# Token logits folded by a matmul, phase steps behind the first mixing, and loads of x issued by ScalarE

### What does this kernel compute?

```python
dtA = A * dt[:, None]
Ct = Cc * (jnp.exp(dtA) - 1.0) / A
K = 2.0 * jnp.einsum('hn,hnl->hl', Ct, jnp.exp(dtA[:, :, None] * jnp.arange(L))).real
y = irfft(rfft(x, 2 * L) * rfft(K, 2 * L))[..., :L] + x * D[:, None]
flat = (y * mask[:, None, :]).reshape(B * S, H)          # rows of 1024 values
logits = jnp.einsum('th,eh->te', flat, router_weight) + router_bias   # 64 experts
scores = jax.nn.softmax(logits, axis=-1)
topk_w, topk_idx = jax.lax.top_k(scores, 8)
w_sum = topk_w.sum(axis=-1, keepdims=True)
out = x + flat * w_sum + w_dense @ expert_bias
```

### What was edited?

- The two halves of the token logits are summed by TensorE: a matmul with `fold` (two 64 x 64 identities, one above the other) takes the place of the transpose, and VectorE's reduction into `token` goes. VectorE and ScalarE read the token logits from PSUM.
- Phase steps 2 to 4 (once in four groups) stand behind `mix(g - 2, k - 2, 0)` instead of ahead of the top-8 work, and GpSimd's residual of that group waits for them.
- The loads of `x_rev` (into `us`) and `x` (into `xs`) are issued by ScalarE, on its own DMA queue.

```diff
+            nc.gpsimd.tensor_tensor(fold[:, :], ident[:, 0:E], ident[:, E:P], ALU.add).then_inc(fold_made, 1)
...
             def tokens(g):
+                if isinstance(g, int) and g == 0:
+                    pe.wait_ge(fold_made, 1)
                 pe.wait_ge(logit_t_ready, g + 1)
                 for j in range(2):
-                    ins = nc.tensor.transpose(token_p[:, j * P:(j + 1) * P], logit_t[:, j * B:(j + 1) * B],
-                                              ident[:, :])
+                    ins = nc.tensor.matmul(token_p[:, j, :], logit_t[:, j * B:(j + 1) * B], fold[:, :], start=True,
+                                           stop=True)
...
-            def add_logits(g):
-
+            def top(g):
+
+                dve.wait_ge(mask_ready, 1 + NC)
                 dve.wait_ge(token_mm, g + 1)
+                for j in range(2):
+                    nc.vector.max(top8[:, j, :], token_p[:, j, :]).then_inc(max_step, 1)
+                dve.wait_ge(max_step, 3 * g + 2)
                 if not (isinstance(g, int) and g == 0):
                     dve.wait_ge(exp_done, g)
-                nc.vector.tensor_reduce(token[:, :, :], token_p.rearrange("p (j t e) -> p j e t", j=2, t=2), AXIS.X,
-                                        ALU.add).then_inc(token_ready, 1)
...
@@ VectorE, group
-                if tables_next and k == 1:
-                    reduce_phases(it + 1, 0, HB, *steady, steps=(2, 3, 4))
                 if there(g - 1):
-                    add_logits(g - 1)
                     top(g - 1)
...
                 if there(g - 2):
                     mix(g - 2, k - 2, 0)
+                if tables_next and k == 1:
+                    reduce_phases(it + 1, 0, HB, *steady, steps=(2, 3, 4))
...
@@ GpSimd, group
+                if k == 1 and there(g + UNROLL - k):
+
+                    pool.wait_ge(tab_dve, STEPS * it + STEPS + 5)
...
@@ ScalarE
+            def load_u(g, it, k):
+
+                if first_too(g - 2, k):
+                    act.wait_ge(s_ready[0], count(0, it, k))
+                act.wait_ge(u_lo_ready, g - 1)
+                if paired(g - 2):
+                    act.wait_ge(s_ready[1], g - 2)
+                nc.scalar.dma_start(us[k % 2][:, :, :, :], x_rev[g]).then_inc(u_loaded[k % 2], 16)
+
+            def load_x(g, k):
+                if not (isinstance(g, int) and g < 2):
+                    act.wait_ge(final, 2 * g - 2)
+                nc.scalar.dma_start(xs[k % 2][:, :, :, :], x[g]).then_inc(x_loaded[k % 2], 16)
...
                     ins.then_inc(exp_done, 1)
+                if there(g + 2):
+                    load_u(g + 2, it, k)
                 if paired(g):
                     copy_middle(g, it, k, 1)
                 if there(g - 1):
                     scale_weights(g - 1)
                 if paired(g + 1):
                     split_pairs(g + 1, it, k + 1, 1)
+                if there(g - 1):
+                    load_x(g - 1, (k - 1) % UNROLL)
...
@@ SyncE, group: the load of us between load_first and load_second, and the load of xs behind load_second, are taken out
```

More of the change, by code:

```diff
@@ L114, in build @@
         logit_t = sb("logit_t", [P, 2 * B])
-        token = sb("token", [P, 2, E])
+        fold = sb("fold", [P, E])
         top8 = sb("top8", [P, 2, TOP])
@@ L163, in build @@
         weight_p = bank_t[:, 256:512]
-        token_p = bank_t[:, 0:256]
+        token_p = bank_t[:, 0:128].rearrange("p (j e) -> p j e", j=2)
         wsum_p = bank_s[:, 0:256]
@@ L218, in build @@
         token_mm = sem("token_mm")
-        token_ready = sem("token_ready")
+        fold_made = sem("fold_made")
         max_step = sem("max_step")
@@ L339, in group @@
                     load_first(g + 1, it, k + 1)
[L340 to L347, removed]
                 if there(g + 1):
                     load_second(g + 1, k + 1)
-                if there(g - 1):
-                    sp.dma_start(xs[(k - 1) % 2][:, :, :, :], x[g - 1]).then_inc(x_loaded[(k - 1) % 2], 16)
             run(sp, group, G + 2)
@@ L594, in group @@
                     act.wait_ge(max_step, 3 * g)
+                    act.wait_ge(drop_done, g)
                     for j in range(2):
-                        ins = nc.scalar.activation(escore[:, j, :], token[:, j, :], ACT.Exp,
+                        ins = nc.scalar.activation(escore[:, j, :], token_p[:, j, :], ACT.Exp,
                                                    bias=neg_max[:, j:j + 1], accum_out=esum[:, j:j + 1])
                     ins.then_inc(exp_done, 1)
+                if there(g + 2):
+                    load_u(g + 2, it, k)
                 if paired(g):
@@ L628, in last_scores @@
                 act.wait_ge(max_step, 3 * (G - 1) + 2 * j + 2)
-                nc.scalar.activation(escore[:, j, :], token[:, j, :], ACT.Exp, bias=neg_max[:, j:j + 1],
+                act.wait_ge(drop_done, G + j)
+                nc.scalar.activation(escore[:, j, :], last_logit_p[j][:, 0:E], ACT.Exp, bias=neg_max[:, j:j + 1],
                                      accum_out=esum[:, j:j + 1]).then_inc(exp_done, 1)
@@ L636, in last_weights @@
                   .then_inc(weight_hi_ready, 1)
+            load_x(G - 1, UNROLL - 1)
             act.wait_ge(weight_mm, G - 1)
@@ L895, in top @@
                     ins = nc.vector.match_replace(out=dropped[:, j, :], in_to_replace=top8[:, j, :],
-                                                  in_values=token[:, j, :], imm_value=LOWEST)
+                                                  in_values=token_p[:, j, :], imm_value=LOWEST)
                 ins.then_inc(drop_done, 1)
@@ L930, in mix, with last_top @@
                   .then_inc(mixed, 1)
-            def last_add_logits(j):
+            def last_top(j):
+                dve.wait_ge(mask_ready, 1 + NC)
                 dve.wait_ge(token_mm, G + j)
+                nc.vector.max(top8[:, j, :], last_logit_p[j][:, 0:E]).then_inc(max_step, 1)
+                dve.wait_ge(max_step, 3 * (G - 1) + 2 * j + 1)
                 if j == 0:
                     dve.wait_ge(exp_done, G - 1)
[L937 to L945, removed]
                 nc.vector.tensor_scalar(neg_max[:, j:j + 1], top8[:, j, 0:1], -1.0, None, ALU.mult, ALU.bypass)\
@@ L948, in last_top @@
                 nc.vector.match_replace(out=dropped[:, j, :], in_to_replace=top8[:, j, :],
-                                        in_values=token[:, j, :], imm_value=LOWEST).then_inc(drop_done, 1)
+                                        in_values=last_logit_p[j][:, 0:E], imm_value=LOWEST).then_inc(drop_done, 1)
             def last_weigh(j):
@@ L1067, in _ @@
             scale(G - 3, UNROLL - 3, 1)
-            add_logits(G - 2)
             top(G - 2)
@@ L1076, in _ @@
             mix(G - 2, UNROLL - 2, 0)
-            last_add_logits(0)
             last_top(0)
@@ L1084, in _ @@
             last_scale(0, 0, NC)
-            last_add_logits(1)
             last_top(1)
@@ L1195, in logits @@
                 if not (isinstance(g, int) and g == 0):
-                    pe.wait_ge(token_ready, g)
+                    pe.wait_ge(exp_done, g)
+                    pe.wait_ge(drop_done, g)
                     pe.wait_ge(weight_t_ready, g)
@@ L1314, in last_tokens @@
                 pe.wait_ge(logit_t_ready, G + j)
-                nc.tensor.transpose(last_logit_p[j], logit_t[:, j * B:(j + 1) * B], ident[:, :])\
-                  .then_inc(token_mm, 1)
+                nc.tensor.matmul(last_logit_p[j][:, 0:E], logit_t[:, j * B:(j + 1) * B], fold[:, :], start=True,
+                                 stop=True).then_inc(token_mm, 1)
             def last_weights(j):
                 pe.wait_ge(weights_ready, G + j)
-                pe.wait_ge(token_ready, G + j)
                 nc.tensor.transpose(last_weight_p[j], weight2[:, j, :, :].rearrange("p t e -> p (t e)"), ident[:, :])\
```

### What does the profiler show before the change?

The page is one execution under the profiler, slowest core; times in us unless marked ns, Lnnn a source line. Parts: engine busy times, 40 slices in busy tenths (PEclk is TensorE's granted clock), DMA queues, the critical chain, the costliest instruction groups (busy, mean ns, idle before and its releaser), DMA issues.

```text
span 604.7 us, 11497 instructions
## 1 busy us (share of the span) xinstructions
PE 559.9 (93%) x3675; PEld 485.3 (80%) x3675; DVE 492.3 (81%) x955; ACT 270.4 (45%) x631; POOL 239.1 (40%) x142
## 2 busy tenths in 40 slices
PE   0599999989998999989999899989999799999995
PEld 0377888879887888878888789878888788888884
DVE  7886887888789888888878888898877888867775
ACT  4165533554364723754345643646236543323110
POOL 3401145543451446332455444533464324333333
PEclk9989999999999999989999999999999899999999
DMA  6278799999999999999999999998998999999953
GB/s 223 71 239 283 264 365 344 382 334 312 351 338 353 343 386 357 332 343 339 350 326 388 345 339 333 340 343 298 390 337 295 342 341 355 345 393 351 337 189 139
DMA packets 85353, 194.02 MB, mean 321 GB/s; under 512 B 9172, under 2 KB 56276, under 8 KB 73172
## 3 DMA queue, kind: packets, MB, share of 16 engines
q1 hardware_dynamic: 85332, 193.75, 91.3%
HBM read 159.00 MB, written 34.73 MB: 320 GB/s over the span
## 4 chain that ended last, share of the span: by engine, by line
PE 71%; DVE 16%; DMA 6%; issue 4%; ACT 2%; SPq 1%; DVEq 0%; ACTq 0%
PE y L1159 32%; PE y L1148 16%; PE bank_t L1201 7%; PE bias_p L1244 5%; PE bias_p L1246 4%; DMA us<-in_x_rev 3%; DVE ph_int L681 2%; DVE u_lo L844 2%; DMA filters<-k_parts 2%; PE bank_s L1113 2%; DVE zs L929 2%; PE bank_t L1220 1%; PE bank_s L1231 1%; PE bank_t L1210 1%; DVE ph L685 1%
## 5 line engine op out<-in xcount | busy, mean ns | idle before, releaser
L400 POOL TENSOR_TENSOR zs<-zs,xs 128x1024 f32<-128x1024 f32 x62 | 148.5, 2395 | 257.0 <-DVE zs L929 141.2
L1159 PE MATMUL y<-u_hi,toe_g 128*128 128x512 f32 x480 | 121.6, 326 | 0.1
L1148 PE MATMUL y<-u_hi,toe 128*128 128x512 f32 (+3 forms) x408 | 111.0, 347 | 2.4 <-DMA toe<-filters 2.4
L410 POOL TENSOR_TENSOR pairs<-us 128x512 f32<-128x512 f32 x45 | 66.3, 1476 | 80.1 <-DVE s_lo L851 43.4
L844 DVE TENSOR_TENSOR u_lo<-us,u_hi 128x2048 fp32r<-128x2048 f32 x32 | 79.9, 2497 | 15.7 <-ACT u_hi L493 15.7
L1159 PEld LDWEIGHTS y<-u_hi,toe_g 128*128 128x128 f32 x480 | 87.5, 193 | 5.5 <-issue 0.3
L493 ACT ACTIVATE u_hi<-us 128x2048 fp32r<-128x2048 f32 x32 | 61.3, 1915 | 48.9 <-DMA us<-in_x_rev 28.9
L929 DVE TENSOR_TENSOR zs<-zs,bias_p 128x1024 f32<-128x1024 f32 x62 | 75.3, 1214 | 5.6 <-PE bias_p L1246 5.5
L1148 PEld LDWEIGHTS y<-u_hi,toe 128*128 128x128 f32 x408 | 72.2, 191 | 8.9 <-DMA toe<-filters 3.3
L1159 PE MATMUL y<-u_lo,toe_g 128*128 128x512 f32 x240 | 78.6, 328 | 0.0
L920 DVE TENSOR_TENSOR zs<-zs,bank_s 128x1024 f32<-128x1024 f32 x62 | 75.1, 1212 | 0.5 <-PE bank_s L1231 0.5
(11 more groups left out here) (163 smaller groups left out, 1054.2 us busy)
## 6 DMA issues: line engine op xcount, KB each, us to landing
us<-in_x_rev SPq DMA_DIRECT2D x32, 1024.0 KB, 9.6
toe_g<-filters SPq DMA_DIRECT2D x32, 1024.0 KB, 11.8
xs<-in_x SPq DMA_DIRECT2D x32, 1024.0 KB, 10.2
toe<-filters SPq DMA_DIRECT2D x31, 1024.0 KB, 7.7
out_dram<-zs SPq DMA_DIRECT2D x31, 1024.0 KB, 8.1
toe_f<-filters SPq DMA_DIRECT2D x60, 256.0 KB, 9.6
toe_e<-filters SPq DMA_DIRECT2D x30, 256.0 KB, 5.1
filters<-k_parts SPq DMA_DIRECT2D x32, 34.0 KB
```

What stands on the lines that cost most here:

```text
L400: nc.gpsimd.tensor_tensor(zs[k % 4][:, cs, :, :], zs[k % 4][:, cs, :, :], xs[k % 2][:, cs, :, :], ALU.add).then_inc(final, 1)
L410: nc.gpsimd.tensor_tensor(pairs[j][:, :, :], us[k % 2][:, 0::2, j, :], us[k % 2][:, 1::2, j, :], ALU.add).then_inc(s_ready[j], 1)
L1148: ins = nc.tensor.matmul(y[j][:, lo:hi, :], tiles[k % 2][:, part, d * P:(d + 1) * P], u[:, lo - d:hi - d, j, :], start=(n == 0), stop=(n = ...
L1159: ins = nc.tensor.matmul(into[:, d:HALF, :], tile(part, d), moving[:, 0:HALF - d, :], start=first and n == 0, stop=n == len(work) - 1, ski ...
```

### How long did it take before?

| quantity | before |
|---|---|
| time, median of 3 runs | 603.31 us (603.18 to 604.92) |
| time of the profiled execution | 606.62 us |
| span of the profiled execution | 604.7 us |
| TensorE matmul busy | 559.9 us (93%) |
| VectorE busy | 492.3 us (81%) |
| ScalarE busy | 270.4 us (45%) |
| GpSimd busy | 239.1 us (40%) |
| DMA | 194.02 MB, mean 321 GB/s |
| mean granted TensorE clock | 0.989 of full speed |

### What was predicted before the run?

TensorE was taken to bound the kernel between head and tail, except for the mixing wait once in four groups. Terms: 603.3 - 10.9 (mixing wait) + 1 (given back) + 3.7 (fold) - 1 (tail) = 596.1 us; range 591 to 604.

### What happened to the run time?

Slower: a run takes 0.55% more time than it did.

| quantity | before | after |
|---|---|---|
| time, median of 20 runs each | 603.40 us (602.47 to 606.99) | 607.11 us (604.34 to 610.81) |
| ratio after / before | | 1.0055, 95% interval 1.0039 to 1.0072 |
| time of the profiled execution | 606.62 us | 605.96 us |
| span of the profiled execution | 604.7 us | 604.2 us |
| TensorE matmul busy | 559.9 us | 565.7 us |

The change made the kernel 0.55% slower. So the traces are compared group by group, where the repeated parts are alike, and the sizes are taken from the timed runs.

A forecast was written before the change was run, and what follows sets the result against it.

The forecast's parts named there:

- the steady groups as bound by TensorE: Between head and tail, nearly every steady stretch of the chain of waits was taken to be matmul on TensorE.
- the phase steps once in four groups as the exception: Once in four groups, phase steps hold VectorE 3.5 us ahead of the first mixing, which the expert mix's second half awaits.
- all 10.9 us of TensorE's wait for the first mixing: Six waits in groups where VectorE reduces phases, 2.3 us at most; moving the steps behind the mixing was to gain 10.9 us.
- The fold's cost on TensorE: Token logits: a matmul replacing two transposes was to cost 0.12 us more, 31 times, 3.7 us in all.
- The loads on ScalarE's queue: Two load issues of about 0.4 us a group were to fit into ScalarE, 45% busy, and move the time little.
- strongest way to the other side: Steady groups: two queues make Toeplitz tiles late, half a microsecond in 30 groups; with the fold about 608 us; slower 0.15.
- The tail: After the loop, two reductions of 0.29 us leave a serial path; 1 us gained with their hand-overs.
- 1 given back: VectorE stays nearly full in the phase-step group, 16.69 of 18 us busy; about 1 us lost again over the run.

### Why was the prediction wrong?

The prediction was 596 us, with 603.3 us before; measured were 607.11 us and 603.40 us.

**Where the kernel is bound.** The prediction took the steady groups as bound by TensorE, with the phase steps once in four groups as the exception. For the kernel before this held: with 0.875 MB of 1 MB left out of one load per group (the load of `x` for the residual, so the output is not the reference's), 27 of the 30 groups between head and tail kept their length to 0.03 us, and the kernel got only 4.1 us faster (604.83 to 600.78 us). What it missed is how near the next limit was: the DMA engines had a share of 0.99 at 346 GB/s from 250 to 390 us, although TensorE waited for no transfer between head and tail (its 2.4 us were in the first 30 us).

**The step that failed: all 10.9 us of TensorE's wait for the first mixing counted as gained, once the phase steps stand behind it.** The wait did go (2.4 us left in the whole change). With the steps moved alone the kernel took 0.9979 of before (0.9948 to 1.0010), that is 1.3 us (0.0021 x 606.97), not told apart from nothing, where 10 were expected. As soon as TensorE went faster, the load of `us`, which stands behind a filter's write and its read in one queue, came later than ScalarE wanted it: 65.6 us of waiting in place of 28.9 us, and VectorE and TensorE waited behind it. With most of the load of `x` left out the same move was worth 11.1 us (600.78 to 589.70 us), and no other wait took it. So the wait and its size were read rightly; the step taken without a reason was that nothing else would bind once it was gone. The transfers, at a DMA share of 0.98 to 1.00, took nearly all of it. The prediction saw that share, but set it only against the second queue.

**The fold's cost on TensorE.** Summing the two halves of the token logits by a matmul was forecast as 0.12 us a group, 3.7 us in all, from the rows of the filter matmul (0.34 us) and of two transposes (0.22 us). Every group without idle time grew by 0.21 us, 6.5 us in 31 groups. The chain's 0.22 us for two transposes was not what they added: the next matmul started 0.13 us after the first of them, against 0.36 us after the first of the fold's.

**A term that was missing: the table load behind a second wait.** Reading the token logits from the bank that VectorE also reads made ScalarE wait for `drop_done`, which VectorE counts up after it has struck out the eight largest, besides `max_step`, which it counts up earlier. Once in four groups (k = 2), behind the sines, the exponential needs a table load; that load got the second wait and started 1.74 us late; VectorE then idled 1.05 us ahead of `rsum`, and the mixing of these groups was late. With most of the load of `x` left out, taking the extra wait away gave 5.5 us (603.12 to 597.60 us); 3.5 us of that is the first k = 2 group, where TensorE idled 1.81 us and the granted clock then fell. With all transfers the change with one wait took 1.0005 of before (0.9975 to 1.0034) in place of 1.0055 (1.0039 to 1.0072), though the two were not measured beside each other. The Trainium skill, page "ScalarE: Activation LUTs", section "What ACT_TABLE_LOAD costs", gives about 1283 ns for the load itself; the traces agree with 1.28 us.

**The loads on ScalarE's queue.** That they move little held only beside the moved steps (0.9971 with both, 0.9979 with the steps alone). Alone on the kernel before, the second queue cost 0.56% (1.0030 to 1.0081). It moved the delay from `us` to the tiles: in the changed kernel `us` landed in 8.8 us in place of 9.6 us and `toe_f` in 12.4 us in place of 9.6 us, with 321 GB/s in both. The prediction's strongest way to the other side had this, late tiles beside the fold's cost for about 608 us. That this lies near the measured 607.11 us is luck: it wanted half a microsecond of waiting in 30 groups, 15 us, and TensorE waited 3.2 us for tiles between head and tail of the changed kernel. The Trainium skill, page "DMA: Bandwidth & Descriptors", section "Issuing engines are not separate DMA queues", says that transfers from different engines run on the same DMA engines and interleave. The traces agree: 321 GB/s with one queue and with two.

**The tail.** One microsecond was forecast as gained by leaving out two reductions. It did not come: from the last weight sum ahead of the tail to the end it took 22.4 us before and 22.9 us after.

**The main cause of the outcome.** That the forecast gain did not come is the transfers: the moved steps gave 1.3 us with all bytes and 11.1 us with most of the load of `x` left out, where 9.9 were forecast (10.9 less 1 given back); this is 8.6 of the 11 us between forecast and measurement. That the kernel came out slower, and not level, is the fold with what it brought. Without it, the moved steps and the second queue took 0.9971 of before (0.9941 to 1.0000); with it, the kernel took 1.0055; with it and one wait in place of two, 1.0005. With the transfers relieved the whole change cost 13.4 us against the moved steps (603.12 against 589.70 us): 6.5 us on TensorE, 5.5 us by the held table load, and 1.4 us that no run takes apart. With all transfers both sizes are less sure. The fold with both waits cost 0.5 to 0.8% (1.0034 against 0.9979, and 1.0055 against 0.9971). The second wait's part of that is 1.6 to 3 us, since its two kernels were not measured beside each other and the intervals of the ratios are up to 0.3% to each side.

### What carries over to other kernels?

A wait on the critical engine is worth its length only as far as the next resource allows. Where the DMA share is near 1.0 in the same windows, cut bytes in an experiment before counting on it. That the critical engine waits for no transfer says little: the lack of room shows in waits of other engines, and the cut must be made on the kernel with the wait removed as well: the cut took 4.1 us off the kernel before, and 13.6 us off the 30 groups between head and tail once the steps were moved.

Work moved from an engine with room to the one that is full is paid in every group: price it by the distance to the next instruction's start, not by the length of its rows.

When an added wait stands ahead of a ScalarE function that needs a table load, look at which instruction carries it, and keep only the later of two waits that one engine counts up in order.

### What did the runs show of the hardware that was not expected?

- After the first of two float32 transposes of 128 x 128 the next matmul started in 0.13 us, after the first of two float32 matmuls with 64 columns (four rows in the trace) in 0.36 us.
- A VectorE `tensor_scalar` on 128 x 768 took 1.47 to 1.65 us in the kernel before where a GpSimd tensor operation ran beside most of it, and 0.56 us with GpSimd idle; the `tensor_tensor` step ahead of it took 0.94 to 0.95 us either way.
- With the steps moved and every load on SyncE's queue, ScalarE waited 65.6 us for `us` at a DMA share of 0.98 to 1.00, and 3.5 us with 15% of the bytes out, at 0.88 to 0.91.
- With two waits and most of the load of `x` left out, TensorE was busy 0.19 of the 2 us from 74 us on, at a granted clock of 1.00 (2.4 GHz, the upper level); from 78 to 80 us it was 0.50 (1.2 GHz, the lower level), and from 82 us on 1.00 again. So the wait came first. The group took 3.5 us longer than with one wait (21.04 against 17.58 us), 1.81 us of it as the wait for the mixing. Not every such wait did this: in the kernel before, waits of 1.93 us at 196 us and at 266 us were followed by a clock of 1.00 over that group and of 0.57 over 267 to 270 us.
